# Four graph layers on a 4096 x 4096 adjacency: two program blocks, with semaphore waits between the stages inside them

**Profiler page.** How to read it: one execution, slowest core, us unless ns; L and a number is a source line. 1 busy time by engine, 2 the same in 40 slices (tenths; PEclk the granted TensorE clock), 3 DMA queues, 4 the chain that set the end, 5 groups by cost and what they waited for, 6 DMA issues and landing times. The chain is left out here.

```text
span 2392.1 us, 36030 instructions
## 1 busy us (share of the span) xinstructions
PE 2070.8 (87%) x15658; PEld 736.6 (31%) x15658; DVE 1735.0 (73%) x2056; ACT 753.9 (32%) x869; POOL 4.5 (0%) x18
## 2 busy tenths in 40 slices
PE   7899998899976777799999989987777789997997
PEld 2224333222221111244444323221111134434333
DVE  5996743188889999955541358869999975555998
ACT  0001000066633333211110036643333311112897
POOL 0000000000000000000000000000000000000000
PEclk9999999999988888799999999988888899998999
DMA  9988999899559999977779989919999987775894
GB/s 374 421 352 364 421 428 428 362 404 372 225 240 401 414 387 417 390 267 269 276 301 396 427 365 381 378 74 394 386 412 393 412 323 281 283 283 229 337 420 176
DMA packets 130220, 828.91 MB, mean 347 GB/s; under 512 B 8464, under 2 KB 10512, under 8 KB 76560
## 3 DMA queue, kind: packets, MB, share of 16 engines
q1 hardware_dynamic: 128016, 825.29, 85.9%
q10 hardware_dynamic: 2048, 1.35, 0.2%
HBM read 690.29 MB, written 136.31 MB: 346 GB/s over the span
## 5 line engine op out<-in xcount | busy, mean ns | idle before, releaser
L1183 ACT ACTIVATE stream<-stream,negmax 128x4096 f32<-128x4096 f32 x128 | 475.2, 3713 | 514.0 <-DVE negmax L1177 514.0
L1136 PE MATMUL ps<-edgeT,node_twice 64*128 64x512 f32 x1024 | 284.5, 676 | 172.8 <-DVE mx L1172 172.7
L1172 DVE CUSTOM_DVE_ANT_0 stream<-ps,stream 128x1024 f32<-128x1024 f32 x296 | 347.8, 1220 | 41.5 <-PE ps L1136 27.2
L1136 PE MATMUL ps<-edgeT,query_twice 64*128 64x512 f32 x1024 | 249.5, 619 | 6.0 <-DVE edgeT L1379 3.7
L577 PE MATMUL ps<-stream,moved_block 128*64 128x512 f32 x960 | 216.3, 600 | 25.5 <-DMA stream<-in_adj 25.5
L1650 PE MATMUL ps<-stream,xw 32*64 32x512 f32 x4096 | 229.6, 589 | 2.6 <-issue 2.0
L1136 PEld LDWEIGHTS ps<-edgeT,node_twice 64*128 64x128 f32 x1024 | 95.2, 203 | 366.6 <-DVE mx L1172 260.6
L1154 PE MATMUL ps<-stream,ones 128*1 128x512 f32 x1024 | 187.0, 869 | 9.4 <-DVE stream L1691 9.4
L1217 ACT ACTIVATE query_twice<-ps,less_one_exponent 128x512 int32<-128x512 int32 x256 | 154.9, 687 | 14.4 <-PE ps L1307 12.1
L1691 DVE SCALAR_TENSOR_TENSOR stream<-stream,cut 128x4096 f32<-128x4096 f32 x34 | 152.5, 4485 | 1.2
L1754 DVE STREAM_TRANSPOSE stream<-spare 128x4096 f32<-128x4096 f32 x22 | 97.5, 4432 | 73.8 <-PE ps L1650 52.9
(11 more groups left out here) (233 smaller groups left out, 1954.2 us busy)
## 6 DMA issues: line engine op xcount, KB each, us to landing
stream<-in_adj SPq DMA_DIRECT2D x122, 2048.0 KB, 15.3
stream<-in_adjT SPq DMA_DIRECT2D x69, 2048.0 KB, 15.1
pruned<-stream SPq DMA_DIRECT2D x64, 2048.0 KB, 10.5
spare<-pruned SPq DMA_DIRECT2D x22, 2048.0 KB, 11.5
query_twice<-pruned SPq DMA_DIRECT2D x22, 2048.0 KB, 11.3
spare<-in_adj SPq DMA_DIRECT2D x20, 2048.0 KB, 10.0
moved_block<-in_adj SPq DMA_DIRECT2D x20, 2048.0 KB, 11.0
node_twice<-pruned SPq DMA_DIRECT2D x20, 2048.0 KB, 11.5
```

Source lines behind the costliest of these rows:

```text
L1136: last = nc.tensor.matmul(ps[:, 2 * slot + h, :], stationary[F * h:F * h + F, rows_n], bank_of(edgeT[F * h:F * h + F, :], c), start=True, ...
L1172: nc.vector.tensor_tensor_reduce(out=prod[s][:, cols], in0=ps[:, 2 * slot:2 * slot + 2, :].rearrange("p a b -> p (a b)"), in1=block_in[:, ...
L1183: nc.scalar.activation(prod[s], prod[s], ACT.Exp, bias=negmax[:, s:s + 1], accum_out=zsum[:, s:s + 1]).then_inc(exp_done, 1)
```

**Old kernel.**

- median time: 2391.56 us
- profiled execution: its own time / span of the trace: 2393.9 us / 2392.1 us
- busy share PE, DVE, ACT: 87%, 73%, 32%
- DMA queue q1: 825.29 MB, 85.9% of 16 engines' span
- chain that ended last: `DMA pruned<-stream`: 10% of the span
- 474 to 679 us (first attend, start of prune): DMA share 0.80, granted clock 0.97
- 1591 to 1925 us (second prune, its row blocks): DMA share 0.92, granted clock 0.83

**Reference program.**

```python
def _layer(x, H, W, Theta, Wq, bq, Wv, bv, iteration):       # run twice, H = adj (4096 x 4096)
    structural = _safe_norm(x @ W, axis=1)
    Q = x @ Wq + bq
    V = x @ Wv + bv
    edge_feat = H.T @ V                                      # front / edge pass
    att = Q @ edge_feat.T * scale * H
    att = jax.nn.softmax(att, axis=1)
    att_scores = att.mean(axis=0)                            # attend
    importance = 0.5 * structural + 0.5 * att_scores
    comp_scores = jax.nn.softmax(importance / TAU)
    comp_mask = comp_scores >= th_comp
    ...
    edge_scores = jax.nn.softmax(cos * H / TAU, axis=1)
    edge_mask = (edge_scores >= th_edge) & comp_mask[:, None]
    H_pruned = H * edge_mask                                 # prune
    ...
    agg = H_pruned.T * dv_isqrt[None, :] @ transformed
    agg = agg * de_inv[:, None]
    msg = dv_isqrt[:, None] * (H_pruned @ agg)
    return jax.nn.relu(msg @ Theta)
...
x = _layernorm(x + _L0_gnn_ref(x, adj, L0_gnn_W, L0_gnn_b), axis=-1)
x = _layernorm(x + _L1_gnn_ref(x, adj, L1_gnn_W), axis=-1)
x = _layernorm(x + _L2_gnn_ref(x, ..., adj), axis=-1)        # two _layer
x = _layernorm(x + _L3_gnn_ref(x, adj, L3_gnn_weight, L3_gnn_bias), axis=-1)
```

**Patch.** The six phases become two: `first_pass` holds front, attend and prune of the first layer, `second_pass` edge pass, attend and prune of the second. The stages become functions that return the semaphore and value by which their product is complete; the engines that start the next stage wait on it. Semaphores of all stages of a block stay allocated until its end. The rest of each stage is unchanged but for its indentation (left out here).

```diff
-        with phase("front") as (block, sem):
+        def front(block, sem):
...
+            return (used, 4 * TILES + NB), (starts_stored, 16)
...
-            with phase(f"i{it}_attend") as (block, sem):
+        def attend(block, sem, it, edges_summed, edge_place_free):
...
                 @block.vector
                 def _(dve):
+                for taken, value in (edges_summed, *edge_place_free):
+                    dve.wait_ge(taken, value)
                     for k in (0, 1):
                         nc.vector.tensor_copy(bank_of(edgeT, k), bank_of(fold4b, k)).then_inc(edge_low, 1)
 
                 @block.scalar
                 def _(act):
+                for taken, value in (edges_summed, *edge_place_free):
+                    act.wait_ge(taken, value)
                     for k in (2, 3):
                         nc.scalar.copy(bank_of(edgeT, k), bank_of(fold4b, k)).then_inc(edge_high, 1)
 
                 @block.sync
                 def _(sp):
+                sp.wait_ge(*edges_summed)
                     for n in range(R, NB):
                         wait(sp, chunk_used, (n - (HELD - 1)) * NC)
                         sp.dma_start(held[n % HELD], adj_b[seq[n]]).then_inc(loaded[n % HELD], 16)
...
+            return (scores_ready, NB * NC), (summed, NB)
 
-            with phase(f"i{it}_prune") as (block, sem):
+        def prune_and_sum(block, sem, it, scores_done, sums_done):
...
                 @block.scalar
                 def _(act):
+                act.wait_ge(*sums_done)
                     take_all_rows(nc.scalar.copy, 1).then_inc(high_taken, 1)
...
+                dve.wait_ge(*sums_done)
                     take_all_rows(v.tensor_copy, 0).then_inc(rows_taken, 1)
...
+                sp.wait_ge(*scores_done)
                     load(R)
                     for n in range(NB):
                         sp.wait_ge(pruned, n + 1)
...
-            if not last_it:
-                with phase(f"i{it + 1}_edge", next_ahead) as (block, sem):
-                    edge_pass(block, sem, cur, next_ahead)
+            return next_ahead
...
+        with phase("first_pass") as (block, sem):
+            edges_summed, starts_kept_back = front(block, sem)
+            scores_done, sums_done = attend(block, of_stage(sem, "attend"), 0, edges_summed, (starts_kept_back,))
+            next_ahead = prune_and_sum(block, of_stage(sem, "prune"), 0, scores_done, sums_done)
+
+        with phase("second_pass", next_ahead) as (block, sem):
+            edges_summed = edge_pass(block, sem, cur, next_ahead)
+            scores_done, sums_done = attend(block, of_stage(sem, "attend"), 1, edges_summed, ())
+            prune_and_sum(block, of_stage(sem, "prune"), 1, scores_done, sums_done)
```

More of the change, by code:

```diff
@@ L571, in _ @@
                         beside[n](pe)
+            return (used, NB)
         def edge_block(n, src):
@@ L1807, in build @@
-            if not last_it:
-                with phase(f"i{it + 1}_edge", next_ahead) as (block, sem):
-                    edge_pass(block, sem, cur, next_ahead)
+            rows_taken, att_ready, chain = sem("rows_taken"), sem("att_ready"), sem("dve_step")
+            high_taken = sem("high_rows_taken")
+            comp_ready, mask_ready, masked = sem("comp_ready"), sem("mask_ready"), sem("nodes_masked")
+            comp_sems = {n: sem("comp_" + n) for n in SOFT}
+            @block.scalar
@@ new lines, in _ @@
+            def _(act):
+                act.wait_ge(*sums_done)
+                take_all_rows(nc.scalar.copy, 1).then_inc(high_taken, 1)
+                global_softmax_scalar(act, comp_sems)
+            @block.gpsimd
+            def _(pool):
+                global_softmax_pool(pool, comp_sems)
+            @block.tensor
+            def _(pe):
+                rows_to_columns(0, lambda half: pe.wait_ge((rows_taken, high_taken)[half], 1))\
+                    .then_inc(att_ready, 1)
+                pe.wait_ge(comp_ready, 1)
+                for c in range(HB):
+                    for h in range(2):
+                        b = 2 * c + h
+                        last = nc.tensor.matmul(fold4b[F * h:F * h + F, P * c:P * c + P],
+                                                comp_b[:, b:b + 1].to_broadcast([P, F]), ident_b[:, :],
+                                                start=True, stop=True)
+                    if c % 4 == 3:
+                        last.then_inc(mask_ready, 1)
@@ new lines, in _ @@
+            @block.vector
+            def _(dve):
+                v = nc.vector
+                do = Chain(dve, chain)
+                dve.wait_ge(*sums_done)
+                take_all_rows(v.tensor_copy, 0).then_inc(rows_taken, 1)
+                do(v.tensor_scalar(st["score"][:, :], st["struct"][:, :], 0.5, None, ALU.mult))
+                dve.wait_ge(att_ready, 1)
+                do(v.tensor_scalar(st["mean"][:, :], columns(0), 0.5 / N, None, ALU.mult))
+                do(v.tensor_tensor(st["score"][:, :], st["mean"][:, :], st["score"][:, :], ALU.add))
+                global_softmax_vector(dve, do, comp_sems)
+                do(v.tensor_scalar(st["comp"][:, :], st["score"][:, :], th, None, ALU.is_ge))
+                v.tensor_copy(comp_b[:, :], st["comp"][:, :]).then_inc(comp_ready, 1)
+                do(v.tensor_scalar(st["refuse"][:, :], st["comp"][:, :], -REFUSE, REFUSE, ALU.mult, ALU.add))
+                do(v.tensor_tensor(st["feat"][:, :], st["norm"][:, :], st["comp"][:, :], ALU.mult))
+                do(v.tensor_scalar(st["feat"][:, :], st["feat"][:, :], FEAT_FLOOR, None, ALU.max))
+                for k in range(4):
+                    dve.wait_ge(mask_ready, k + 1)
+                    v.tensor_tensor(bank_of(edgeT, k), bank_of(fold4b, k), bank_of(accT, k), ALU.mult)\
+                        .then_inc(masked, 1)
@@ new lines, in prune_and_sum @@
+            HELD = 6
+            places = [held[0], held[1], held[4], held[2], held[3], q2[:, :]]
+            loaded = [sem(f"block_loaded{s}") for s in range(HELD)]
+            stored = [sem(f"block_stored{s}") for s in range(SL3)]
+            scores_ready, chunk_used, max_ready = sem("scores_ready"), sem("chunk_used"), sem("max_ready")
+            seen = sem("scores_seen")
+            exp_done, cut_ready, pruned = sem("exp_done"), sem("cut_ready"), sem("pruned")
+            seq = [24, 25, 23, 21, 22, *range(26, NB), *range(21)]
@@ new lines, in prune_and_sum @@
+            R, LEAD = 5, 11
+            summed, rows_ready, deg_ready, inverse_ready, copies_ready, copies_taken = (
+                sem(n) for n in ("block_summed", "edge_sums_taken", "edge_sums_ready", "edge_inverse_ready",
+                                 "inverse_copied", "inverse_taken"))
+            moved_ready, deg_floor, deg_root = sem("moved_ready"), sem("deg_floor"), sem("deg_root")
+            node_chain = sem("node_step")
+            node_sems = {n: sem("node_" + n) for n in SOFT}
@@ new lines, in prune_and_sum @@
+            chunk_loaded = [sem(f"chunk_loaded{s}") for s in range(3)]
+            gathered, turned, aggT_taken, agg_turned, agg_scaled, scattered = (
+                sem(n) for n in ("gathered", "turned", "gathered_taken", "aggregate_turned",
+                                 "aggregate_scaled", "scattered"))
+            msg_taken, out_ready, out_taken = sem("msg_taken"), sem("out_ready"), sem("out_taken")
+            next_ahead = [sem(f"last_layer_loaded{s}") for s in range(7)] if last_it else loads_ahead(f"i{it + 1}_edge")
@@ new lines, in prune_and_sum, with first_row, place, buffer @@
+            norm = LayerNorm(sem) if last_it else None
+            chunk_slot = [spare_block, slot[6], slot[7]]
+            groups, CH = 8, 4
+            by_place = accT[:, :].rearrange("p (m q r) -> p q m r", q=4, r=32)
+            turned_pair = [stream[:, 2 * y:2 * y + 2, :].rearrange("p s n -> p (s n)") for y in range(3)]
+            def first_row(c):
+                return (24 + 8 * c) % NB
+            def place(n):
+                return (n + 8) % NB
+            def buffer(t):
+                return places[t.k % HELD]
@@ new lines, in _, with load_chunk, wait_stored, load @@
+            @block.sync
+            def _(sp):
+                def load_chunk(x):
+                    g, c = divmod(x, CH)
+                    rows_c = slice(first_row(c), first_row(c) + 8)
+                    sp.dma_start(chunk_slot[x % 3].rearrange("p (n j) -> p n j", n=8),
+                                 Hp[rows_c].rearrange("n p j -> p n j")[:, :, BANK * g:BANK * g + BANK])\
+                        .then_inc(chunk_loaded[x % 3], 16)
+                def wait_stored(blocks):
+                    for s in range(SL3):
+                        sp.wait_ge(stored[s], 16 * len(range(s, blocks, SL3)))
+                def load(n):
+                    sp.dma_start(places[n % HELD], adj_b[seq[n]]).then_inc(loaded[n % HELD], 16)
+                sp.wait_ge(*scores_done)
+                load(R)
```

(191 more changed lines are left out.)

443 lines of the change are left out of this document (115 added, 328 removed).

**Effect.** Run time stayed within half a per cent, down by 0.31%.

The changed kernel takes 2386.13 us (median of 15 runs, 2380.00 to 2389.52), the kernel before, timed in turn with it, 2393.25 us (15 runs, 2389.42 to 2397.74). The ratio is 0.9969, with a 95% interval of 0.9960 to 0.9978: 7.1 us by the medians, and by the interval 5.3 to 9.6 us. The profiled executions took 2393.9 us before and 2383.07 us after; two single executions of one kernel lie up to 9.5 us apart, so their difference, 10.8 us, is not read as the effect.

A forecast was written before the change was run, and what follows sets the result against it. The handover between stages was taken as the bound at four places: gaps of 4.49 us, less 0.28 us for remaining semaphore waits, save 4.2 us. From 2391.56 us that gives 2387.4 us, range 2384.0 to 2391.0.

The forecast's parts named there:

- The four gaps: Between stages, last matmul to first copy: 1.15, 0.83, 1.36 and an assumed 1.15 us, 4.49 us, less 0.28 us for waits.
- The rest moves along rigidly: Everything outside the four gaps was to shift earlier with its length unchanged, adding nothing to the 4.2 us saved.
- The clock as the way to a slower kernel: TensorE's granted clock was to fall a little with less idle time, costing 3 us.
- strongest way to the other side: Prune-stage load and store bursts falling against each other differently, 4 us, and a lower TensorE clock, 3 us: 2394 us.
- Loads and stores of the prune stages: Transfer bursts falling differently after the shift were to cost half a per cent of two stages of about 330 us, 4 us.
- The meeting that stays: The one stop of all engines kept, between the two passes; no change in its length was counted.
- The earlier load: The prune stage's first adjacency load can go out some microseconds earlier, but its block is used sixth; counted as nothing.

**Why the prediction came out as it did.**

The main cause of the 7.1 us is idle time taken off the path at four places: 4.16 us of gap, of which 0.55 us came back at the meeting between the passes, so 3.6 us. The other half was not in the prediction's sum. TensorE's lower granted clock behind idle time is a part of it. The sum stages, the second halves of the prune stages, may be another: together they are 3.4 us shorter in the trace after than in the one before. How it divides between the two is not shown.

**The four gaps.** The prediction read gaps of 1.15, 0.83 and 1.36 us between the last matmul of a stage and the first copy of the next, took the fourth as 1.15, and left 0.07 us for each semaphore wait: 4.2 us. Measured, the fourth was 1.05 us, and the gaps closed from 4.39 to 0.23 us, 4.16 us. This term held.

**The rest moves along rigidly.** Everything but the gaps was to keep its length. This is the step that failed. It made the saving 4.2 us where 7.1 us were measured (5.3 to 9.6 by the interval), so the time, 2386.13 us, is 1.3 us under the 2387.4 that was forecast, inside the range of 2384.0 to 2391.0, and against a kernel before that was timed 1.7 us higher on the day. That the time lies so near the forecast is luck: the kernel before came out higher and the saving larger. The saving is over 0.2% by its whole interval, which the prediction held less likely (0.36) than a change within 0.2% (0.57).

One thing that was missing is that TensorE can run the next stage's first matmuls at a lower clock after a pause. Behind the gap at the end of the front stage the same sixteen score matmuls took 5.40 us before (clock 0.76 over 7 us) and 3.85 us after (1.00). The experiment that isolates it, at longer gaps, put pauses of 4.8 us at the four places of the changed kernel: with TensorE idle it took 2410.04 us, with 14 matmuls of zeros in each pause 2403.21 us. Against the changed kernel's median, from other runs, the idle pauses added 23.9 us for 19.0 us of gap, the filled ones 17.1 us. So in pauses of this length an idle microsecond costs about 1.25 us, and the part above its length goes away when TensorE runs. That the price holds for gaps of 1 us is not shown.

The Trainium skill, "TensorE: Matmul & The Clock Gate", section "What's actually happening", says that "the default state is throttled, and activity releases the throttle". The traces agree: at the edge pass's end the clock was 0.57 over the first 7 us behind an idle pause of 4.8 us, and 1.00 behind the same pause with matmuls in it.

**The clock as the way to a slower kernel.** The prediction's strongest way to the other side had the granted clock fall with less idle time, for 3 us. The sign was wrong. Behind that first gap it was the higher clock that came with less idle time, and the mean over the executions did not fall: 0.940 in the changed kernel (15 executions), 0.939 in the kernel before (33, timed beside the experiments), 0.938 with filled and 0.935 with idle pauses (5 each).

**Loads and stores of the prune stages.** The same way to a slower kernel had them fall against each other differently, for 4 us (its half a per cent of the two stages is 3.4 us). It did not come: from its copies to the first transposition of its sum stage the prune stage took 337.0 and 337.9 us before, 337.1 and 337.5 us after. An earlier start did shift these stages without shortening them, as the prediction said.

**The meeting that stays.** The prediction counted nothing for it. It grew from 1.09 to 1.64 us, so 0.55 us were given back. It now clears the semaphores of three stages instead of one, and the clearing alone went from 0.33 to 0.76 us.

**The earlier load.** The prediction gave nothing for the first adjacency load of the prune stage going out earlier (1573.63 instead of 1591.31 us in the second pass). With this load alone put back behind the column sums the kernel took 2385.95 us, as the changed kernel does. Measured as above, the prune stage took 336.0 and 336.7 us with the late load, 337.1 and 337.5 us with the early one. So the traces bear the zero out; the times alone (ratio 0.9976, 0.9966 to 0.9987, against 0.9969) don't exclude a few microseconds.

**What stays open.** 4.16 less 0.55 is 3.6 us, and the interval begins at 5.3: at least 1.7 us are something else. Two things in the traces could be it, and no run separates them.

The first is the clock. The start-ups of the four stages, from the first copy to the first exponentials, give 1.4 us in the two traces compared (7.86, 16.03, 6.97, 16.50 us before; 6.98, 15.12, 6.96, 16.88 us after). The fourth got longer although its gap closed, and in the second pass of the kernel before the clock was at 0.50 already ahead of the gap. In a single trace a gap of 1 us did or did not cost the clock. Of the four attend stages behind a gap of 1.05 to 1.15 us, in the kernel before and in the one changed at the two attend-to-prune places alone, one start-up was 0.9 us longer and three lost nothing. Prune stages took 16.03 and 16.50 us behind gaps of 0.83 and 1.36 us, and on average 15.4 us in the six cases with a gap of under 0.1 us (14.98 to 16.88), in the changed kernel, the one with the late load and the one changed at two places. The differences of these averages over the four places make about 2.3 us, an estimate from few traces.

The second is the length of the two sum stages together. From the first transposition to the copies of the result it was 507.2 us in the kernel before, with six program blocks, and 514.2 us with twelve more blocks. It was 505.9 us in the kernel that changed two places alone, with four, and 503.2 to 504.1 us in the five traces of kernels with two. So it grows with the number of blocks in all eight traces. Part of it is idle time of TensorE for which nothing waited for is shown. Whether the number of blocks does this, or something that changes with it in the program, was not tried.

**What to carry to other kernels.**

A gap that TensorE spends idle may not be over when the next matmul starts: count the gap, and then look at the duration of the first matmuls and the granted clock behind it. Compare the stages far from the change too, and in more than one trace. Read the gap of a meeting from the last matmul to the first copy (0.8 to 1.4 us here), expect to get nearly all of it by waiting on the product instead, and count what the meetings that stay grow by. Where an idle wait can't be removed, matmuls of zeros into a free bank can keep the clock: in waits of 4.8 us at four places they saved 6.8 us. In shorter waits this was not tried.

**What the runs showed of the hardware.**

- Three more meetings in a row at a place lengthened its gap by 2.5 to 3.2 us, while the kernel lost 21 us for twelve, nearly twice the gaps. Of the rest 3.9 us lay behind the gaps, and 7.0 us in sum stages where no meeting was added.
- Clearing is part of a meeting and grows with it: 0.33 us in the trace before, for the semaphores of one stage, 0.76 us after, for those of three.
- Behind 4.75 us without matmuls, sixteen score matmuls of 64x512 took 6.71 us instead of 3.84; two traces differ by 1.5 us (5.40 and 3.85) at the same matmuls behind gaps of equal length (1.15 and 1.14 us).
- Fourteen bf16 matmuls of zeros, 3.2 us in a pause of 4.8 us, were enough: the granted clock behind it was 1.00, against 0.57 behind the idle pause at the same place.
- The clock was down without a gap as well: the last sixteen column sums of an attend stage took 1.90 us in one pass and 3.59 us in the other, at a clock of 0.50, in one execution.
